# Moving half an inverse transform's sums from VectorE to GpSimd, and re-ordering the work around the first expert units

**Trace summary.** The page is one execution under the profiler, slowest core; times in us unless marked ns, Lnnn a source line. Parts: engine busy times, 40 slices in busy tenths (PEclk is TensorE's granted clock), DMA queues, the critical chain, the costliest instruction groups (busy, mean ns, idle before and its releaser), DMA issues.

```text
span 285.4 us, 5292 instructions
## 1 busy us (share of the span) xinstructions
PE 272.3 (95%) x1785; PEld 223.7 (78%) x1785; DVE 230.2 (81%) x487; ACT 170.3 (60%) x602; POOL 149.4 (52%) x231
## 2 busy tenths in 40 slices
PE   8999999889999999898999999999999999999993
PEld 6798888567686959585979697878878696977993
DVE  4797999978899997996999599869888774975701
ACT  1138484755738369766896687678577854540333
POOL 4599944793154447487476759657946110110112
PEclk9999999999999999999999999999999999999998
DMA  7994000002994400490078009501950592197102
GB/s 210 378 333 105 1 0 2 0 0 93 420 332 150 195 1 2 167 421 7 1 260 336 0 8 359 231 1 24 412 196 2 203 391 75 23 393 253 41 0 74
DMA packets 16523, 43.54 MB, mean 153 GB/s; under 512 B 1776, under 2 KB 11376, under 8 KB 12272
## 3 DMA queue, kind: packets, MB, share of 16 engines
q1 hardware_dynamic: 14992, 40.45, 38.5%
q10 hardware_dynamic: 1376, 2.76, 2.7%
q0 software_dynamic: 128, 0.00, 0.1%
HBM read 40.84 MB, written 2.36 MB: 151 GB/s over the span
## 4 chain that ended last, share of the span: by engine, by line
PE 75%; DVE 12%; ACT 5%; DMA 3%; issue 3%; POOL 2%; SPq 0%; POOLq 0%; DVEq 0%; ACTq 0%
PE ps L600 30%; PE ps L485 13%; PE ps L575 4%; PE ps L557 4%; PE ps L586 4%; PE ps L596 4%; PE ps L564 4%; PE ps L509 4%; DVE third L1510 3%; DMA first<-in_L_attn_x 3%; PE ps L493 2%; PE ps L531 2%; PE ps L518 1%; DVE second L1510 1%; PE ps L445 1%
## 5 line engine op out<-in xcount | busy, mean ns | idle before, releaser
L600 PE MATMUL ps<-w_out,third 128*128 128x128 f32 x704 | 89.6, 275 | 0.4 <-DVE third L1510 0.4
L600 PEld LDWEIGHTS ps<-w_out,third 128*128 128x128 f32 x704 | 83.9, 192 | 0.8 <-DVE third L1510 0.8
L1510 DVE TENSOR_TENSOR third<-ps,first 128x512 f32<-128x512 f32 x80 | 49.3, 682 | 1.6 <-DMA first<-gates 1.2
L1121 POOL TENSOR_TENSOR ve<-ssq,eps 128x4 f32<-128x4 f32 x15 | 3.0, 201 | 59.5 <-ACT xy L845 59.4
L813 ACT ACTIVATE first<-ps 128x512 f32<-128x512 f32 x32 | 19.1, 597 | 24.4 <-PE ps L575 13.1
L600 PE MATMUL ps<-w_out,second 128*128 128x128 f32 x192 | 27.3, 277 | 0.3
L596 PEld LDWEIGHTS ps<-w_out,first 128*128 128x128 f32 x128 | 20.6, 192 | 7.2 <-issue 7.2
L600 PEld LDWEIGHTS ps<-w_out,second 128*128 128x128 f32 x192 | 24.1, 192 | 0.8 <-DVE second L1510 0.8
L596 PE MATMUL ps<-w_out,first 128*128 128x128 f32 x128 | 24.7, 275 | 0.0
L853 ACT ACTIVATE xy<-ps,rs 128x128 f32<-128x128 f32 x60 | 17.1, 373 | 9.0 <-POOL rs L1125 9.0
L485 PE MATMUL ps<-second,third 128*128 128x256 f32 x96 | 21.6, 380 | 0.8 <-issue 0.8
(11 more groups left out here) (242 smaller groups left out, 625.1 us busy)
## 6 DMA issues: line engine op xcount, KB each, us to landing
first<-gates SPq DMA_DIRECT2D x32, 1024.0 KB, 7.4
out<-xy SPq DMA_DIRECT2D x7, 256.0 KB, 4.1
third<-in_inv ACTq DMA_DIRECT2D x1, 1536.0 KB, 12.2
third<-in_fwd SPq DMA_DIRECT2D x2, 512.0 KB, 12.9
w_out<-in_L_ffn_w SPq DMA_DIRECT2D x2, 512.0 KB
xy<-in_L_attn_x SPq DMA_DIRECT2D x2, 384.0 KB, 10.5
xy<-in_L_attn_x ACTq DMA_DIRECT2D x1, 512.0 KB, 5.8
third<-in_fwd ACTq DMA_DIRECT2D x1, 512.0 KB, 8.3
```

The source lines that it names most:

```text
L600: last_ = mm(target[:, at], hs[(EXPERTS * n + e) % 16][:, at], w_out[l][:, 1 + e], start=False, stop=(e == EXPERTS - 1))
L1510: tt(hs[(EXPERTS * n + e) % 16], rows[:], wbc[n % 2][:, e], MUL).then_inc(scaled, 1)
```

**Timings so far.**

| what | value |
|---|---|
| median of 3 runs | 287.04 us |
| the profiled execution: its own time, its span | 287.2 us, 285.4 us |
| PE, DVE, ACT, POOL busy, share of the span | 95%, 81%, 60%, 52% |
| DVE in 74.30 to 86.80, 86.80 to 99.40 and 99.40 to 104.40 us | 12.43 of 12.50, 12.50 of 12.60, 5.00 of 5.00 us |
| POOL in the same stretches | 5.13, 6.34 and 2.64 us |
| longest part of the chain that ended last | PE, 75%; DVE 12% |

**Computes.**

```
x = layernorm(x + causal_conv(x, t))          # rfft / irfft of length 2n, 512 taps
x = layernorm(x + moe(x, layer 0 weights))
x = layernorm(x + damped_oscillator(x))       # ph ** t as a filter, by fft
x = layernorm(x + moe(x, layer 1 weights))
moe(x) = swiglu(x @ w_shared_in) @ w_shared_out
         + sum over e of top2_softmax(x @ w_gate + bias)[:, e] * (swiglu(x @ w1_shared) @ w2[e])
```

**Change tried.** Six things change, in the stretch from 40 to 105 us; the slots after it keep their order.

- The last twelve sums of half 1 (parts 2 to 4 of `inverse_transform(1, ...)`) become `inverse_sums(2)`, `(3)`, `(4)` on POOL, between `table_sums` 6, 7 and 8. Two of them were fused multiply-adds; ACT now scales their operands (`scale_differences`, `halve_sums`). `moments1` of batches 2 and 3 waits for all twelve.
- Unit 0's product stays in ps2, and unit 1's routed up and product take ps5 (`routed_ps`). Unit 2's routed up waits for unit 0's eight `scaled` and stands before unit 1's experts.
- PE's start-up order is new: no dummy matmuls, the transposes of group 0 inside the last row sum, f4 before the logits, the second logits inside i0, f5 before i1, the transpose of the routing weights inside i2. Half 1's banks follow.
- Group 3's `normalise1` goes from DVE to ACT; DVE's `multiply_spectra(1, 4)` goes before the routing steps.
- ACT's `table_products(9)` goes from before slot 0 into slot 1, behind `squares(0)`, and `factor_products(0)` goes behind `normalise(0)`; POOL's `table_sums(9)` goes into slot 1.
- New waits: PE's `shared_up(0)` on both kept row sums, PE's `routed_up(1)` and DVE's `scale_rows(1)` on all 24 kept inverse tiles, DVE's last sum of part 1 on ACT's first scaling.

```diff
+INV_SUMS = INV[INV.index("um") + 1:]
-    ("f0", "f1", "f2", "f3", "i0", "f4", "i1", "f5", "i2", "i3", "i4", "i5"))]
+    ("f0", "f1", "f2", "f3", "f4", "i0", "i1", "f5", "i2", "i3", "i4", "i5"))]
...
-        routed_ps, h_first = ps[2], xT[GROUPS - 1]
+        def routed_ps(n):
+            return to_tok3 if n == 1 else ps[2]
...
                 if n == 1:
-                    pe.wait_ge(h_done, 2)
-                if n >= 2:
+                    pe.wait_ge(z_kept, 24)
+                if n == 2:
+                    pe.wait_ge(scaled, EXPERTS)
+                if n >= 3:
                     pe.wait_ge(scaled, EXPERTS * n)
...
+            def scale_differences():
+                act.wait_ge(dve_inv[1], after(INV, "rm"))
+                rows = tile_at(1, INV_AT["rm"], INV_AT["sm"])
+                run(rows, rows, ACT.Copy, scale=ROOT).then_inc(inv_scaled, 1)
+            def halve_sums():
+                act.wait_ge(dve_inv[1], after(INV, "m"))
+                run(tile_at(1, INV_AT["ph"], INV_AT["mh"]), tile_at(1, INV_AT["p"], INV_AT["m"]), ACT.Copy, scale=0.5).then_inc(
+                    inv_scaled, 1)
...
+            def inverse_sums(part):
...
+                if part == 2:
+                    pool.wait_ge(dve_inv[1], after(INV, "um"))
+                    pool.wait_ge(z_kept, 24)
+                    tt(at("e"), tile_at(1, 0), tile_at(1, 1), ADD).then_inc(pool_inv, 1)
+                    tt(at("o"), tile_at(1, 0), tile_at(1, 1), SUB).then_inc(pool_inv, 1)
+                    own("o")
+                    tt(at("ep", "t1"), at("e", "o"), at("p", "m"), ADD).then_inc(pool_inv, 1)
+                    pool.wait_ge(inv_scaled, 2)
+                    tt(at("f", "q"), at("e", "o"), at("ph", "mh"), SUB).then_inc(pool_inv, 1)
+                    own("ep")
+                    tt(y(0, 3), at("ep", "t1"), at("aR", "t2"), ADD).then_inc(pool_inv, 1)
...
-                dve.wait_ge(dve_inv[b // 2], after(INV, "y1") if first_ + count == TILES else len(INV))
+                if b // 2:
+                    dve.wait_ge(pool_inv, len(INV_SUMS))
```

More of the change, by code:

```diff
@@ L312, in build @@
         products, spectra, z_block, z_kept = sem("products"), sem("spectra"), sem("z_block"), sem("z_kept")
-        dve_inv = [sem(f"dve_inv{h}") for h in range(2)]
+        dve_inv, pool_inv = [sem(f"dve_inv{h}") for h in range(2)], sem("pool_inv")
+        inv_scaled = sem("inv_scaled")
         pool_col, pool_tab, act_tab = sem("pool_col"), sem("pool_tab"), sem("act_tab")
@@ L460, in bank_free, with transform_block @@
                     pe.wait_ge(z_kept, 2 * (6 * half + i + 1))
-            def transform_block(half, kind, i):
+            def transform_block(half, kind, i, between=None):
                 k, turn = ORDER[i], TURNS[half].index((kind, i))
@@ L485, in transform_block, with add_rows @@
                         last_ = mm(target, matrix[:, k, 2 * o + q, :], rows, start=(q == 0), stop=(q == 1))
+                    if o == 0 and between:
+                        between()
                 last_.then_inc(done, 1)
-            def add_rows(k):
+            def add_rows(k, between=None):
                 for o, terms in enumerate(ROW_SUMS[k]):
@@ L494, in add_rows @@
                                    start=(n == 0), stop=(n == len(terms) - 1))
+                        if o == 1 and n == 0 and between:
+                            between()
                 last_.then_inc(sums_done, 1)
@@ L639, in slot @@
                     shared_up(n + 1)
-                if n == 1:
-                    routed_gate(n + 1)
-                    between[0].append(lambda: routed_up(n + 1))
-                elif n in NEXT_TURN:
+                if n in NEXT_TURN:
                     batch = ROUTES_OF[ROUTE_SLOT[n - 1]][0]
@@ L802, in copy_channels @@
                         act.wait_ge(factored, 4)
-                    if norm == 1 and k == GROUPS - 1:
-                        act.wait_ge(scaled, EXPERTS)
                     target = xT[k][:]
@@ L991, in _ @@
             silu(0, 0)
+            keep_inverse(1, 1)
+            silu(0, 1)
             table_products(3)
-            silu(0, 1)
             copy_gates(0)
-            keep_inverse(1, 1)
+            keep_inverse(1, 2)
             table_products(4)
-            keep_inverse(1, 2)
             keep_inverse(1, 3)
+            scale_differences()
             table_products(5)
@@ L1003, in _ @@
             silu(1, 0)
+            halve_sums()
             silu(1, 1)
-            for j in range(7, DOUBLINGS):
-                table_products(j)
+            table_products(7)
+            table_products(8)
             for n in range(UNITS):
@@ L1107, in product_sums, with own, at, y @@
                 tt(spec[half][k][1], p1[:, 0:HALF], p1[:, HALF:2 * HALF], ADD).then_inc(spectra, 1)
+            def inverse_sums(part):
+                def own(name):
+                    pool.wait_ge(pool_inv, after(INV_SUMS, name))
+                def at(name, other=None):
+                    return tile_at(1, INV_AT[name], other and INV_AT[other])
+                def y(n, other=None):
+                    return xy[:, n, HALF:] if other is None else xy[:, n:other + 1:other - n, HALF:]
+                if part == 2:
[9 more added lines that the diff above has]
+                    tt(y(0, 3), at("ep", "t1"), at("aR", "t2"), ADD).then_inc(pool_inv, 1)
+                if part == 3:
+                    own("f")
+                    tt(at("s", "w"), at("rm", "sm"), at("uu", "f"), ADD).then_inc(pool_inv, 1)
+                    tt(at("qr"), at("q"), at("r"), ADD).then_inc(pool_inv, 1)
+                    tt(at("qm", "gv"), at("q", "g"), at("r", "v"), SUB).then_inc(pool_inv, 1)
+                    own("qm")
+                    tt(y(1, 2), at("qr", "w"), at("s", "gv"), ADD).then_inc(pool_inv, 1)
+                if part == 4:
+                    tt(y(4, 6), at("w", "ep"), at("gv", "aR"), SUB).then_inc(pool_inv, 1)
+                    tt(y(5), at("qr"), at("s"), SUB).then_inc(pool_inv, 1)
+                    tt(y(7), at("qm"), at("um"), ADD).then_inc(pool_inv, 1)
             def scale_shift1(piece):
@@ L1203, in _ @@
             product_sums(1, 2)
+            product_sums(1, 3)
             small_table(0)
+            product_sums(1, 4)
             small_table(1)
             small_table(2)
-            product_sums(1, 3)
-            table_sums(3)
-            product_sums(1, 4)
-            for j in range(4, DOUBLINGS):
+            for j in range(3, 7):
                 table_sums(j)
+            inverse_sums(2)
+            table_sums(7)
+            inverse_sums(3)
+            table_sums(8)
+            inverse_sums(4)
             first_state()
@@ L1356, in inverse_transform @@
                     own("p")
-                    stt(at("um"), at("rm"), -ROOT, at("uu"), MUL, ADD).then_inc(step, 1)
+                    if half:
+                        dve.wait_ge(inv_scaled, 1)
+                        tt(at("um"), at("uu"), at("rm"), SUB).then_inc(step, 1)
+                    else:
+                        stt(at("um"), at("rm"), -ROOT, at("uu"), MUL, ADD).then_inc(step, 1)
                 if part == 2:
```

67 lines of the change are left out of this document (29 added, 38 removed).

**After the run.** Change in run time: -1.2%.

The changed kernel took 283.71 us (median of 4 executions, 282.98 to 286.16), the kernel before 287.02 (4, 286.78 to 288.77): ratio 0.9882, 95% interval 0.9849 to 0.9916. The forecast was 283.1 us, the range 282.2 to 286.0. The profiled execution took 282.98 us (span 281.2), 4.2 us less than the one before. Measured again beside its variants it took 285.43 us (8 executions, 283.47 to 287.1), ratio 0.9897 (0.9861 to 0.9934). Its fastest executions lie at the forecast and the others up to 4 us above; where these come from is the larger part of what follows.

What follows compares the result with a forecast made beforehand. PE, busy 95% of the span, was taken as the bound. Gains 3.4 - 0.2 - 1.15 + 0.1 + 1.06 + 0.6 = 3.8 us, 3.9 by walking the rows, gave 283.1 us, range 282.2 to 286.0.

Steps and rivals of the forecast that it cites:

- Dummies and start-up waits: PE's start-up: two dummy matmuls (0.86 us) and four waits for copies (2.6 us) go; one new 0.2 us wait stays.
- The first SiLU: Before unit 0's routed gate: PE newly waits 1.1 to 1.2 us; unit 1's shared gate begins at about 72.1.
- Unit 0's products at 73.4, first tile at 78.5: DVE starts these products at 73.4 instead of 75.1; the tile ends at 78.5 instead of 80.8, gain 2.2 us.
- the change does not move DVE's start: Rival, chance 0.08: unit 0's products still start at 75.1, so 2.2 us of gain go; 285.3 us.
- Unit 1's first tile: Unit 1's products end before PE needs them, so the tile takes 2.01 us, not 3.07; gain 1.06, reaching 3.3 us.
- POOL's price: Twelve sums on POOL at 1.27 us (512 columns) and 0.73 (256), ending between 88.6 and 90.5 us.
- rival of dear sums: Chance 0.07: POOL pays 1.73 times per sum, ending near 99, total 290.5 us; gains begin to go from 91.9.
- ACT in slot 1: ACT begins group 4's normalise at 95.3 and ends at 96.9, 0.9 us before PE needs it.
- rival of an ACT bound: Chance 0.22: ACT's queue in slot 1 runs 2.6 us later, PE waits 1.7 us before group 4's transposes; 284.8 us.
- 0.6 us stall: PE's idle time between 99.44 and 104.37, around group 4's transposes: goes if group 4 is normalised by about 97.8.
- The sum: All terms on PE together: 3.8 us gained, 3.9 by the walk through the timeline rows.
- faster by over 1%: Outcome of a time under 284.2 us, given chance 0.63, the same as the forecast.

Runs made afterwards that it cites:

- the dummies alone: The change with the two dummy matmuls put back ahead of group 0's transposes: 286.46 us, ratio 0.9922 to the kernel before.
- wide dummies: The start-up's original 22 dummy matmuls of 256 columns, as in the change itself: 285.43 us when measured again, ratio 0.9897.
- SBUF product: The change with unit 0's routed product in an SBUF tile again instead of its PSUM bank: 292.18 us, ratio 1.0128 to the kernel before.
- the sums: The change with the twelve sums back on DVE and without ACT's two scalings: 288.89 us, ratio 1.0005 to the kernel before.
- table 9: The change with table 9's products on ACT and sums on POOL back ahead of slot 0: 286.38 us, ratio 0.9937 to the kernel before.
- copy first: The change with ACT's copy of inverse block i0 moved ahead of the exponentials: 285.0 us, ratio 0.9892 to the kernel before.
- three and seven more sums: The change with three or seven spare 128x512 sums added on POOL: 286.64 us, ratio 0.9944, and 293.62 us, ratio 1.0163.
- narrow dummies: The change with 46 start-up dummy matmuls of 128 columns for 22 of 256: 283.8 us; with the twelve sums also back on DVE: 288.01 us.

**Why the prediction was right, and where it was not.**

- **Dummies and start-up waits (3.4 us go, 0.2 stays).** Right: the four waits are gone, the 0.2 us is there, and the dummies alone are worth 0.8 us at unit 1's shared gate. (The terms as printed add up to 3.46; the four waits before rounding are 2.53, so 3.4 stands.)
- **The first SiLU (1.1 to 1.2 us).** The wait came, the only long one, and is 0.70 us. ACT was as walked: the SiLU ended at 63.15, forecast 59.5 + 3.7 = 63.2. PE came later than walked, its block i1 ended at 62.5 instead of 62.1, so what looked like wait was partly work. The place behind it holds, 72.04 for 72.1.
- **Unit 0's products at 73.4, first tile at 78.5.** They started at 72.92 and the second tile began at 78.17, in place of 80.78. This is the mis-sized term, put 0.5 us too late: the fifth copy ended at 71.34 and not at 71.6, and the three sums took 1.55 us (71.37 to 72.92) and not 1.8. The step named 0.6 us of margin for the broadcast; in this profile it was 0.4. In five of the nine profiles of the change and its variants that have the wide dummies, though in neither of the change itself, DVE waited 1.3 to 2.1 us for the broadcast. This is the rival "the change does not move DVE's start", given 0.08 and 285.3 us. Its condition was met far more often, by a cause that no row of before showed as a risk: there DVE came 1.7 us after the landing.
- **Unit 1's first tile (1.06 us) and the gain of 3.3.** Its tile takes 2.01 us (87.73 to 89.74). Unit 3's shared gate begins at 95.77, forecast 96.1, before 99.44.
- **POOL's price and the room behind it.** The sums took 1.27 and 0.73 us, the low price; the SBUF product shows the high one. POOL ended at 87.95, under the 88.6 forecast: it began at 73.42 and not at 73.7, the tables 7 and 8 cost the low price (2.4 us), and the sums follow each other a few hundredths closer than their lengths. The point from which gains go, put at 91.9, lies at 90. (In the rival of dear sums, 105.1 less 101.2 is 3.9 us and not 3.5; nothing rests on it.)
- **ACT in slot 1.** It began group 4 at 94.47 (forecast 95.3) and ended 1.4 us before PE asked; the rival of an ACT bound did not happen in either profile of the change. The 0.6 us stall is gone: unit 3's shared gate to unit 2's experts took 4.31 us, the 4.32 of work.
- **The sum.** 4.3 us on PE against 3.9, the difference from the products' start. The time of the profiled execution is 282.98 us where the walk gave 283.3. The medians are above the forecast because of what the walk had no term for, the late broadcast and the lower clock; for the change's own executions that is argued from its variants, since in both of its profiles the broadcast was on time. Where it and the SBUF product made unit 0's first tile 2.2 to 5.1 us longer (the sums, table 9 and SBUF product runs), the next tiles ran at the lower clock and cost 1.3 to 2.1 us more; where the tile was 1.5 to 2.1 us longer (copy first, three and seven more sums) they did not. The chance of "faster by over 1%" leaned on a median under 284.2; 283.71 and 285.43 lie on both sides. That the first median came so near the forecast is in part luck: of the change's twelve executions only four took under 284.2 us, two of the first four and two of the eight after them, and the median of all twelve is 285.1, nearer to the 285.3 of that rival than to 283.1.

What stays open: why the packet comes 1.2 to 2.0 us after the issue in some executions and 9 us after it in others of the same instruction stream, and how often in executions without a profile. That the packet delays the transfers, and not a third thing both, rests on the table, on the fourth broadcast and the write, and on the moved packet; it wasn't possible to place the packet at will (with the same narrow dummies it lay at 66.25 and at 77.25). Not undone in a run of their own were the new start-up order but for the dummies, group 3's `normalise1` on ACT and the earlier `multiply_spectra(1, 4)`: their share is read from places in the timeline.

**What to carry to other kernels.**

When a change takes away a wait, look up what else lands just before the work that now starts earlier, and how much that landing varies over executions; a transfer with 0.5 us of margin is the next bound. Price a new wait of the matmul engine with what follows it: in all five cases here of 2.0 us and more of waiting in one piece, the rows right behind ran at the lower clock. Where GpSimd takes work beside VectorE, try VectorE's large operand in PSUM, and judge an undone part from an execution whose earlier waits match, not from the difference of two medians.

**What the runs showed of the hardware.**

- A 16 KB packet, by the counts of TensorE's instructions, within a 1 MB broadcast (issue to landing 4.2 to 4.8 us otherwise) goes with a landing of 6.2 to 6.9 us; the packet itself takes 1.2 to 2.2 us there and 0.9 to 1.0 outside. Within the 64 KB write it goes with 2.0 to 2.5 us for 1.5 to 1.6. TensorE doesn't wait for it (the 28 matmuls of the transform blocks at that time took 6.21 us with and without); the transfer's user does.
- 128x512 products on VectorE beside GpSimd sums: 0.61 us each from PSUM and SBUF, 1.21 from two SBUF tiles (0.66 in the kernel before, with little on GpSimd beside them); the sums 1.27 and 1.59 to 1.71 us.
- After TensorE waited 2.0 to 2.2 us for its first tables, the granted clock was 0.86 over 8 to 20 us, and the first row sum 1.6 to 1.8 us later.
